# A vision tower on one core: the attention stage takes three images a step, with half-precision split projections

## The diff under test

A step now takes three images, 43 steps for 128 images (the last step holds two). The head has 127 tokens and the tail 42, so the three tails make one tile of 126 and there are four tiles a step. The columns of `hnT` are ordered so within a triple, and the token stage writes them in that order. The projections are f16: ScalarE casts the tokens to a high part, VectorE subtracts to get a low part, the weights are split once, and each projection is three products. The one is added to the queries on ScalarE instead of VectorE. The lower bound on the sum of exponentials is gone: the tiles have one further key row, whose score is a constant and whose weight is small beside any real sum. The queries and keys, the values and the exponentials each have one buffer instead of two, the loads of plain tokens three instead of four, and the f32 weights three instead of four. Scores, exponentials and attended values lie across banks. Batches are up to five steps, in the sizes 2, 3, 5, 5, 5, 5, 5, 4, 3, 3, 2, 1 (before: fourteen of four, then 3, 2, 2, 1), and the routing of a batch is spread over one more step. The slot plan and the expert stage are the same.

```diff
-HEAD = 9 * GRID
+TRIPLES = -(-IMAGES // 3)
+HEAD = 127
-BATCH = 4
-BATCHES = [(4 * b, 4) for b in range(14)] + [(56, 3), (59, 2), (61, 2), (63, 1)]
+BATCH_SIZES = [2, 3, 5, 5, 5, 5, 5, 4, 3, 3, 2, 1]
+NO_KEY = -46.0 * 4.0 * float(np.sqrt(np.float32(D)))
...
-                    nc.scalar.activation(columns[:, t:t + n, :], both[:, :, :, 0], ACT.Copy)
-                    nc.scalar.activation(columns[:, odd:odd + n, :], both[:, :, :, 1], ACT.Copy).then_inc(s_hnT, 1)
+                    heads = max(0, min(n, HEAD - t))
+                    if heads:
+                        nc.scalar.activation(pair_columns(X_H1 + t, X_H2 - X_H1, heads), images(0, t, heads, 0, 2), ACT.Copy)
+                    if heads < n:
+                        nc.scalar.activation(pair_columns(X_T0 + TAIL + t + heads - HEAD, TAIL, n - heads),
+                                             images(heads, t, n - heads, 0, 2), ACT.Copy)
+                    nc.scalar.activation(groups[:, X_H0 + t:X_H0 + t + n, 0:TRIPLES - 1].unsqueeze(3), images(0, t, n, 2, 1),
+                                         ACT.Copy).then_inc(s_hnT, 1)
...
-        tqk = sb("tanh_qk", [128, 2, 2, PAIR])
-        q1 = sb("tanh_q_plus_one", [128, 2, PAIR])
-        v1 = sb("tanh_v_and_twos", [128, 2, 3, D + 1])
-        e = sb("exp_scores", [128, 2, E_COLS])
+        x_hi, x_lo = (sb(n, [128, 2, TRIPLE], F16) for n in ("x_hi", "x_lo"))
+        tqk = sb("tanh_qk", [128, 2, TRIPLE])
+        v1 = sb("tanh_v_and_twos", [128, TILES, D + 1])
+        e = sb("exp_scores", [128, E_COLS])
...
+                def x_high(p):
+                    if p >= 2:
+                        act.wait_ge(s_vps, p - 1)
...
+                    nc.scalar.activation(x_hi[:, p % 2, :], hnT[:, p * TRIPLE:(p + 1) * TRIPLE], ACT.Copy).then_inc(s_xhi, 1)
...
+                def plus_one_q(p):
+                    act.wait_ge(s_tqk, p + 1)
+                    nc.scalar.activation(tqk[:, 0, :], tqk[:, 0, :], ACT.Identity, bias=1.0).then_inc(s_qk, 1)
...
+                def x_low(p):
...
+                    nc.vector.tensor_tensor(x_lo[:, p % 2, :], hnT[:, p * TRIPLE:(p + 1) * TRIPLE], x_hi[:, p % 2, :],
+                                            ALU.subtract).then_inc(s_xlo, 1)
...
-                    nc.vector.tensor_scalar(den[:, 0, :], o[:, :, D], 1e-30, None, ALU.max).then_inc(s_den, 1)
-                    nc.vector.reciprocal(den[:, 1, :], den[:, 0, :]).then_inc(s_den, 1)
+                    nc.vector.reciprocal(den[:, :], o[:, :, D]).then_inc(s_den, 1)
...
+                        last.then_inc(s_h2 if k == TILES - 1 else s_tail, 1)
...
                 def queries_keys(p):
...
-                        last = nc.tensor.matmul(qk_ps[:, k, :], kept.w_qkv[:, k, :], x, start=True, stop=True)
+                        nc.tensor.matmul(qk_ps[:, k, :], p_hi[:, k, :], hi, start=True, stop=False)
+                        nc.tensor.matmul(qk_ps[:, k, :], p_hi[:, k, :], lo, start=False, stop=False)
+                        last = nc.tensor.matmul(qk_ps[:, k, :], p_lo[:, k, :], hi, start=False, stop=True)
...
                 def scores(p):
...
+                    products(E_T, X_T0, TAILS, X_T0, TAILS)
+                    mask(E_T, 1, TAILS)
+                    products(E_1, X_H1, HEAD, X_H1, HEAD)
+                    mask(E_1, 0, HEAD)
+                    products(E_0, X_H0, HEAD, X_H0, TOKENS)
+                    mask(E_0, 0, HEAD)
+                    if p >= 1:
+                        pe.wait_ge(s_tail, (TILES - 1) * p)
+                    nc.tensor.matmul(s_ps[0:HEAD, E_1T:E_1T + TAIL], tqk[:, 1, X_H1:X_H1 + HEAD],
+                                     tqk[:, 0, X_T0 + TAIL:X_T0 + 2 * TAIL], start=True, stop=True)
+                    products(E_2T, X_H2, HEAD, X_T0 + 2 * TAIL, TOKENS)
+                    mask(E_2, 0, HEAD).then_inc(s_sps, 1)
...
                 def attend(p):
...
+                    for i, (at, k) in enumerate(zip(TAIL_COLUMNS, (3, 1, 2))):
+                        nc.tensor.matmul(o[0:TAILS, 0, :], e[0:KEYS, at:at + TAILS], v1[0:KEYS, k, :], start=i == 0, stop=False)
+                    nc.tensor.matmul(o[0:TAILS, 0, :], e[0:TAILS, E_T:E_T + TAILS], v1[0:TAILS, 0, :], start=False, stop=True)
+                    for k, at in ((1, E_1), (2, E_2), (3, E_0)):
+                        last = nc.tensor.matmul(o[0:HEAD, k, :], e[0:KEYS, at:at + HEAD], v1[0:KEYS, k, :], start=True, stop=True)
+                    last.then_inc(s_ops, 1)
...
-                for n in range(STEPS):
-                    if n < PAIRS:
-                        plus_one_q(n)
+                    placing, choosing, rooting = (batch_ending(n - lag) for lag in (4, 3, 2))
+                    if placing is not None:
+                        read_ranks(placing)
+                    if choosing is not None and placing is None:
+                        read_logits(choosing)
+                    if n + 1 < TRIPLES:
+                        x_low(n + 1)
...
+                    if placing is not None:
+                        place(placing)
+                        if choosing is not None:
+                            read_logits(choosing)
+                    if choosing is not None:
+                        choose(choosing)
+                    if rooting is not None:
+                        rstd(rooting)
+                    if 0 <= n - 1 < TRIPLES:
                         add_attended(n - 1)
                         moments(n - 1)
```

More of the change, by code:

```diff
@@ L43 @@
 IMAGE_CHUNKS = 8
-PAIRS = IMAGES // 2
-HEAD = 9 * GRID
+TRIPLES = -(-IMAGES // 3)
+HEAD = 127
 TAIL = TOKENS - HEAD
-PAIR = 2 * TOKENS
-BATCH = 4
-BATCHES = [(4 * b, 4) for b in range(14)] + [(56, 3), (59, 2), (61, 2), (63, 1)]
+TRIPLE = 3 * TOKENS
+TILES = 4
+X_H1, X_H0, X_T0 = 0, HEAD, 2 * HEAD
+X_H2 = X_T0 + 3 * TAIL
+BANK = 512
+BATCH = 5
+BATCH_SIZES = [2, 3, 5, 5, 5, 5, 5, 4, 3, 3, 2, 1]
+BATCHES = [(sum(BATCH_SIZES[:i]), n) for i, n in enumerate(BATCH_SIZES)]
+RING = 15
 EXPERTS = 8
@@ L91, in constants @@
     c[:, C_RUN0:C_RUN0 + EXPERTS] = e * REGION
[L93 to L97, removed]
+    for tile, rows in enumerate((3 * TAIL, HEAD, HEAD, HEAD)):
+        at = slice(EXPERTS * tile, EXPERTS * (tile + 1))
+        c[:, C_VALID:C_LAST][:, at] = np.where(k[:, None] < rows, EXPERTS - e, 0)
+        first = (TAIL, 0, 0, rows)[tile]
+        c[:, C_LAST:C_OUT][:, at] = np.where((k[:, None] >= first) & (k[:, None] < rows), EXPERTS - e, 0)
+    c[:, C_OUT] = np.where(k < TAIL, 2 * DUMMY, 0)
+    image = np.array([2, 0, 1, 2])[k // TAIL]
+    c[:, C_ID0] = TOKENS * image + HEAD + k % TAIL
+    for tile in range(3):
+        c[:, C_ID0 + 1 + tile] = TOKENS * tile + k
     c[:, C_HALF] = np.where(k == 0, 0.0, 0.5)
@@ L357, in write_hnT, with images, pair_columns @@
                     act.wait_ge(s_tp, q + 1)
-                    columns = hnT[:, :].rearrange("p (b t) -> p t b", t=PAIR)
-                    odd = TOKENS + t - HEAD if t >= HEAD else TOKENS + TAIL + t
-                    both = tp[q % 2][:, 0:n * D].rearrange("p (t b k) -> p t b k", t=n, k=2)
-                    nc.scalar.activation(columns[:, t:t + n, :], both[:, :, :, 0], ACT.Copy)
-                    nc.scalar.activation(columns[:, odd:odd + n, :], both[:, :, :, 1], ACT.Copy).then_inc(s_hnT, 1)
+                    groups = hnT[:, :].rearrange("p (g x) -> p x g", x=TRIPLE)
+                    turned = tp[q % 2]
+                    step = turned.ap[0]
+                    def images(i, first, count, image, of_three):
+                        return bass.AP(tensor=turned.tensor, offset=turned.offset + D * i + image,
+                                       ap=[step, [D, count], [3, TRIPLES if of_three == 2 else TRIPLES - 1], [1, of_three]])
+                    def pair_columns(at, stride, count):
+                        first = groups[:, at:at + 1, :]
+                        return bass.AP(tensor=first.tensor, offset=first.offset,
+                                       ap=[first.ap[0], [1, count], [TRIPLE, TRIPLES], [stride, 2]])
+                    heads = max(0, min(n, HEAD - t))
[6 more added lines that the diff above has]
+                                         ACT.Copy).then_inc(s_hnT, 1)
                 for c in range(2):
@@ L669, in sem @@
             return nc.alloc_semaphore("attn_" + name)
[L671 to L677, removed]
+        HINS = 3
+        KEYS = HEAD + 1
+        TAILS = 3 * TAIL
+        N = [TAILS, HEAD, HEAD, HEAD]
+        X_AT = [X_T0, X_H1, X_H2, X_H0]
+        E_T, E_1 = 0, TAILS
+        E_0 = E_1 + HEAD
+        E_0T, E_Z0 = E_0 + HEAD, E_0 + TOKENS
+        E_1T = BANK
+        E_Z1 = E_1T + TAIL
+        E_2T = E_Z1 + 2 * TAIL
+        E_2 = E_2T + TAIL
+        E_COLS = E_2 + HEAD
+        TAIL_COLUMNS = [E_0T, E_1T - TAIL, E_Z1]
+        O_AT = 5 * BANK - (D + 1)
         upper_bf = sb("upper_bf", [128, 128], BF16)
@@ new lines, in attention @@
+        pay = sb("payload", [128, RING, TILES, PAY])
+        bn6 = sb("bn_stats2", [128, TILES, 6])
```

(136 more changed lines are left out.)

278 lines of the change are left out of this document (126 added, 152 removed).

## What the kernel has to compute

```python
h = tok(x, gamma, beta, W, b)                       # (128, 169, 128)
h = h + attn(layernorm(h), Wq, Wv, Wk)
h = h + ffn(layernorm(h), Ws, bs, W1, b1, W2, b2)
def attn(query, Wq, Wv, Wk):
    q, k, v = sigmoid(query @ Wq), sigmoid(query @ Wv), sigmoid(query @ Wk)
    score = einsum('bqu,bku->bqk', q, k) / sqrt(128)
    masked = where(triu(ones((s, s), bool)), -inf, score)   # token t sees the tokens before t
    rest = softmax(masked[:, 1:, :], axis=-1)
    attn = concatenate([zeros((B, 1, s)), rest], axis=1)    # the first token attends to nothing
    return einsum('bqk,bku->bqu', attn, v)
def ffn(x, ...):      # each token goes to the expert with the largest softmax probability
    out = einsum('te,etd->td', one_hot(argmax(probs)), gelu(xt @ W1 + b1) @ W2 + b2)
    return out * prob_max
```

## The kernel as it stood

| | |
|---|---|
| time, median of 3 | 915.61 us (914.88 to 916.33) |
| profiled execution | 916.01 us, span 914.1 us |
| TensorE busy | 816.5 us, 89% of the span |
| VectorE busy | 727.9 us, 80% |
| ScalarE busy | 600.5 us, 66% |
| GpSimd busy | 581.3 us, 64% |
| first projection of the attention stage starts | 242.65 us |
| last scores of the attention stage end | 571.84 us |
| one f16 residual of 1,024 columns on VectorE | 1,225 ns, mean of 92 |

### One profiled run, no edit

How to read it: one execution, slowest core, us unless ns; L and a number is a source line. 1 busy time by engine, 2 the same in 40 slices (tenths; PEclk the granted TensorE clock), 3 DMA queues, 4 the chain that set the end, 5 groups by cost and what they waited for, 6 DMA issues and landing times. The chain is left out here.

```text
span 914.1 us, 27036 instructions
## 1 busy us (share of the span) xinstructions
PE 816.5 (89%) x7876; PEld 751.3 (82%) x7889; DVE 727.9 (80%) x2874; ACT 600.5 (66%) x1378; POOL 581.3 (64%) x670
## 2 busy tenths in 40 slices
PE   3569999999699999999999999249999999999994
PEld 2569999999488888989889999238999999999983
DVE  5779999999678777777777778737888888888872
ACT  2658999999544444444444444038899898989982
POOL 3429999999204655666656557705666666687764
PEclk9779999999799999999999999669999999999997
DMA  9957988984414333322222222322332323233320
GB/s 357 426 204 271 327 305 286 332 292 172 146 32 127 98 87 93 89 77 68 68 73 74 70 70 59 98 56 64 86 88 83 90 76 86 76 90 85 90 71 5
DMA packets 74800, 122.20 MB, mean 134 GB/s; under 512 B 14845, under 2 KB 63359, under 8 KB 72026
## 3 DMA queue, kind: packets, MB, share of 16 engines
q1 hardware_dynamic: 60058, 98.06, 32.3%
q0 software_dynamic: 14080, 22.55, 8.2%
q10 hardware_dynamic: 576, 0.54, 0.2%
HBM read 85.77 MB, written 36.29 MB: 134 GB/s over the span
## 5 line engine op out<-in xcount | busy, mean ns | idle before, releaser
L807 POOL DMA_INDIRECT rows_by_expert<-attn_payload,attn_row_index x192 | 194.5, 1013 | 162.6 <-DVE attn_row_index L1060 108.4
L1406 POOL DMA_INDIRECT out<-ffn_out_rows,ffn_rows x184 | 201.6, 1096 | 108.0 <-DVE ffn_x_n L1467 64.9
L618 PE MATMUL bank<-tok_scaled_weights,tok_x_row 128*128 128x128 f32 x1216 | 144.8, 276 | 4.0 <-DVE tok_scaled_weights L539 3.5
L618 PEld LDWEIGHTS bank<-tok_scaled_weights,tok_x_row 128*128 128x128 f32 x1216 | 140.6, 192 | 7.4 <-DVE tok_scaled_weights L539 6.1
L1435 ACT ACTIVATE ffn_gelu<-bank,b_sb 128x256 f32<-128x256 f32 x368 | 143.8, 481 | 2.6 <-PE bank L1536 2.6
L406 POOL TENSOR_SCALAR tok_scaled_weights<-tok_w,tok_gamma 128x128 f32<-128x128 f32 x169 | 116.7, 700 | 23.1 <-PE bank L603 19.3
L1552 PE MATMUL bank<-w_hi,ffn_gelu_hi 128*128 x736 | 131.1, 219 | 0.0
L1484 DVE TENSOR_TENSOR ffn_gelu_lo<-ffn_gelu,ffn_gelu_hi 128x1024 f16<-128x1024 f32 x92 | 112.7, 1225 | 22.7 <-ACT ffn_gelu_hi L1446 20.6
L1554 PE MATMUL bank<-w_hi,ffn_gelu_lo 128*128 x736 | 130.3, 219 | 0.0
L1553 PE MATMUL bank<-w_lo,ffn_gelu_hi 128*128 x736 | 130.2, 219 | 0.0
L336 ACT ACTIVATE tok_scaled_weights<-tok_w,tok_gamma 128x128 f32<-128x128 f32 x355 | 115.6, 388 | 19.1 <-PE bank L603 8.9
(11 more groups left out here) (206 smaller groups left out, 1976.1 us busy)
## 6 DMA issues: line engine op xcount, KB each, us to landing
tok_x_row<-x_tiles SPq DMA_DIRECT2D x13, 3328.0 KB, 12.3
ffn_rows<-rows_by_expert SPq DMA_DIRECT2D x92, 132.0 KB, 2.2
hnT<-x_img SPq DMA_DIRECT2D x8, 1352.0 KB, 22.2
h_rows<-tok_h_row SPq DMA_DIRECT2D x13, 832.0 KB, 13.1
attn_h_in<-h_rows SPq DMA_DIRECT2D x64, 117.0 KB
attn_w_ffn_f<-w SPq DMA_DIRECT2D x8, 512.0 KB, 3.9
attn_h_in<-h_rows SPq DMA_DIRECT2D x128, 26.0 KB
rows_by_expert<-attn_payload,attn_row_index POOLq DMA_INDIRECT x192
```

Of the source, the lines that this page charges most:

```text
L618: last = nc.tensor.matmul(o, tile(t, k), wg[:, t % 4, k, :], start=False, stop=k == TILES_IN - 1 and i == n - 1)
L807: nc.gpsimd.indirect_dma_start(out=kept.by_expert[:, :], out_offset=bass.IndirectOffsetOnAxis(ap=idx[0:n, b % 4, 3 * j + k:3 * j + k + 1], ...
L1406: nc.gpsimd.indirect_dma_start(out=out[:, :], out_offset=bass.IndirectOffsetOnAxis(ap=pay[:, j % SLOT_UNROLL, k, D + 3:D + 4].bitcast(I32) ...
```

## Forecast, written ahead of the run

TensorE was taken as the limit of the attention stage. 915.6 us, less 48 for 43 steps of 6.5 us, plus 11 for stalls, start and drain, gave about 878 us, 8 times in 10 between 866 and 894.

## Measured

The kernel now needs 28.8% more time.

The changed kernel takes 1,179.26 us (1,177.09 to 1,181.08, 4 runs) against 915.69 us: the ratio is 1.288, 95% interval 1.285 to 1.291. It is 264 us slower.

A forecast was written before the change was run, and what follows sets the result against it.

The forecast's parts named there:

- the start: Kernel start: four casts come ahead of the first product; 3 us together with the drain's longer batches.
- the drain: End of the attention stage: longer batches; 3 us together with the start's four casts.
- every transfer at nothing: No term for loads or scatters; only the token stage's transposed writes were named, at no change.
- the scores that wait for VectorE's first three tiles: Attention stage: scores wait behind a single-buffered bank, listed against the gain; with batch work or weight splits, stalls some 8 us.
- a round trip over ScalarE and VectorE through the single buffers: Attention steps above 7.6 us, 43 steps above 328 us, 925 us in all; slower had chance 0.04.
- 6.5 us of TensorE work: Attention stage: a three-image step takes 6.5 us, 43 steps 280 us, against 64 steps in 329 us before.
- the f32 projections of the kernel before: Attention step before the change: projections taken as 1.32 us from the gaps between trace rows.
- the new projections: Attention step: six f16 products of 507 columns at 0.45 to 0.48 ns a column, 1.4 us.
- 8 us of stalls: Attention stage: steps that also carry a batch's work or a weight split stall TensorE, some 8 us in all.
- VectorE's work: Attention stage: grows to 3.93 x 4/3 + 0.2, about 5.5 us of a 6.5 us step.
- its saving: Whole kernel: 48 us less in the attention stage, 11 us added back, from 915.6 to about 878 us.

## Afterwards

### Why the prediction was wrong

The forecast was 878 us with a chance of 0.95 for faster; measured were 1,179 us, 1.288 times the kernel before. It was wrong in direction.

1. **The main cause: the number 127.** The change makes the head of an image 127 tokens instead of 117. 127 is a prime, and both kinds of transfer with one row per partition, the loads of plain tokens and GpSimd's scatters, get slow at it. With the load of 127 rows and the scatters of 127 rows both made 128 rows, and nothing else of the change undone, the kernel took 902.5 us: 277 us less than the changed kernel, and 1.5% faster than the kernel before. In the kernel before, loads of 117 rows made no engine wait, and the same rows as 112 + 5 took 915.1 us, no more than in one; as 113 + 4 they cost 64 us (979.3 us), and 127 rows cost 102 us (1,017.2 us), with packets running one at a time in two thirds of the time in these two and in 3 to 4% in the others. The Trainium skill has a rule for it on its page "DMA: Bandwidth & Descriptors", section "Why a DMA increments its semaphore by 16 and not by 1": a transfer is given the largest number of engines up to 16 that divides the size of the slowest dimension on both its sides, with 127 partitions on one engine as its example. The loads agree with that rule, by which 117 rows have 13 engines, 112 have 16, and 113 and 127 have one. Which engine carried a packet the traces don't record; one at a time is what they show. For the scatters the reason is not shown: the same passage has an exception for some direct copies of GpSimd and names no scatter by indices, and the runs show only what the row count costs.

2. **The load's share.** The load of a step is now 381 packets of 512 B, and one after the other they take about 12.2 us at 32 ns each, against 6.55 us that TensorE needs. VectorE waited 153 us for these loads, and TensorE's scores 146 us for VectorE. With the scatters alone made 128 rows the kernel took 1,055.8 us, so the load alone costs 153 us over the 902.5 us with both.

3. **The scatters' share.** GpSimd takes 2.55 us for a scatter of 127 rows and about 1.0 us for one of 104, 117, 126 or 128. With the load alone made 128 rows the kernel took 1,119.2 us, so the scatters alone cost 217 us. The two shares do not add up, 370 against 277 us, because they hide behind each other: in the changed kernel the slow loads make the steps long and so leave GpSimd the time for part of its work. The rest of that work shows as 74 us more between the last tanh and the expert stage, of which 66 us went when the scatters alone were made 128 rows.

4. **The step of the prediction that failed: the list of what the change moves.** The sum had terms for TensorE and VectorE, for the start and for the drain, and put every transfer at nothing without a reason, though the diff changes the row count of each load of plain tokens and each scatter of the attention stage. What the runs showed in its place: the load of 127 rows is worth 153 us and the scatters of 127 rows 217 us, each with the other made 128 rows, and 277 us together. The only rows on transfers were the busy shares in the kernel before, 0.25 for DMA and 28 of 50 us for GpSimd, and they say nothing about a transfer whose packets go one at a time. The prediction had named the place where it hurts, the scores that wait for VectorE's first three tiles: VectorE can't make them before the load is there and the scatters have given back the tiles that it writes.

5. **The strongest way to the other side was named wrongly.** The prediction's one case for a slower kernel was a round trip over ScalarE and VectorE through the single buffers, with steps over 7.6 us and 925 us in all. With both row counts at 128 the same buffers gave steps of 6.55 us where nothing waited, and TensorE waited 9.5 us in 250 us. The price was wrong too: 1,179 us.

6. **The terms that were there held nearly.** The step was put at 6.5 us of TensorE work from the gaps of the trace before; with both counts at 128, 6.55 us was measured between two projections. (One gap was misread: the f32 projections of the kernel before were given 1.32 us, which is the duration of their row, where the gap to the next is 1.16. The sum did not use it; the new projections were put at 1.4 us by the column and took 1.29.) The first to the last tanh took 299.6 us with both counts at 128, 7.13 us a step in the mean, where the forecast had about 6.7 with its 8 us of stalls (43 x 6.5 + 8 = 288 us): TensorE was busy 286 us of it and idle 13.5, since steps with rank products, weight splits and waits at the logits cost more than allowed. VectorE's work was put at about 5.5 us a step and was 4.8. The start and the drain were put at 3 us together and were 3.6 and 6.0 us longer than before. So the forecast's 878 us missed even this kernel by 24 us, and its saving was 12.8 us instead of 37: the longer mean step makes about 19 of the 24 us (43 x 7.13 against 288 us), the ends about 7.

Open: with the load alone made 128 rows, GpSimd's 171 scatters took 3.0 us each from the first to the last, where duration and usual gap make 2.5 us. The difference is idle time of up to 6.6 us before a scatter, for which the trace shows no releaser. It was not tried what it is.

### What to carry to other kernels

When a change alters how many rows a transfer has, look at the divisors of the new count before anything else: loads of 112, 117 and 128 rows and scatters of 104, 117, 126 and 128 were quick here, a load of 113 and loads and scatters of 127 were not, at fewer or nearly the same bytes. Both slow counts are primes; a count whose largest divisor up to 16 is small but above 1 was not tried for a large transfer. If the tile wants such a count, move 128 rows and ignore or drop the last, or split off a remainder (112 + 5). The split cost nothing here (915.1 us), and with 128 rows the steps came back to TensorE's own 6.55 us. A low busy share of DMA in the profile is no warning: it was 0.25 before and 0.27 after the change; the warning is a wait of an engine for a load that no engine's work explains.

### What the runs showed of the hardware

- A scatter on GpSimd by one index for each partition took about 1.0 us of the engine for 104, 117, 126 and 128 rows (medians 0.97 to 1.01), and 2.55 us for 127. The packets of GpSimd's queue, the stores of the expert stage included, were 42,768 with 127 rows and 12,048 with 128, and all of the 30,720 additional ones are of 32 B or less. From issue to landing a scatter took 7.7 us in the median in the kernel after and 3.4 us where only the scatters' row count was 128.
- Packets of 512 B that run one at a time cost about 26.6 ns each with quick scatters beside them (254 of them in a step of 6.76 us), while a packet was listed at 28 ns in the mean; with scatters of 127 rows beside them it was 32 ns. Where a 32 B packet of the scatter queue stood between each two, they started 52 ns apart instead of 23.5.
- A load that drains slowly holds the queue that issues it: three loads of 42 rows were issued over 12.6 us behind one of 127 rows, and over 3.2 us in a step with both counts at 128.
- TensorE's granted clock is at the lower of its levels of 1.2 and 2.4 GHz (0.50) in the stretch from 800 to 850 us, in which it does nothing, and 0.81 on average from 500 to 550 us, where it waits for a third of the time; with both counts at 128 it is 0.97 to 1.00 from 400 to 550 us. The lower clock follows from the waits and is not a cause, as it comes back when the two row counts alone are changed.
